# Whole tiles for the causal attention's PV products, reordered score products and fewer transposes, in a pre-norm block on 8 cores

## The chip, the cores and the metric

One Trainium2 chip, all 8 cores. Each core takes 2 of the 16 sequences and computes them whole; the cores exchange nothing. The metric is the device time of the slowest core, in microseconds (us), the median of several runs.

## What is computed

The input is 16 sequences of 512 tokens with 128 features. The result is the input plus two branches of its layer norm: a causal attention with 16 heads of size 64, and a small transformer of two layers (8 heads of size 64, local attention in windows of 64, gated MLP of width 341).

```python
xn = _layernorm(x, axis=-1)
x = x + _L0_attn_ref(xn, W_qkv, b_qkv, W_out, b_out) + _L0_ffn_ref(xn, wqkv, ..., w2, b2)

def _L0_attn_ref(x, W_qkv, b_qkv, W_out, b_out):
    ...
    scores = jnp.einsum('bqhi,bkhi->bhqk', Q, K) / jnp.sqrt(jnp.float32(HEAD_SIZE))
    scores = scores + mask                       # causal
    probs = jax.nn.softmax(scores, axis=-1)
    vals = jnp.einsum('bkhi,bhqk->bqhi', V, probs)
    return vals.reshape(B, S, NUM_HEADS * HEAD_SIZE) @ W_out + b_out

def _layer(x, wqkv, qs, ksc, wo, lg, lb, w1, b1, w2, b2):   # twice
    h = shift_token(x)
    ...                                          # l2 norm of q and k, rotary, local attention
    x = x + o @ wo
    h = shift_token(x)
    mu = h.mean(-1, keepdims=True)
    var = h.var(-1, keepdims=True)
    h = (h - mu) / jnp.sqrt(var + 1e-05) * lg + lb
    ...                                          # gated MLP
    return x + h @ w2 + b2
```

## The kernel before

The work of a core is cut into tasks: `a_...` tasks belong to the causal attention, `f_...` tasks to the local transformer, `s_...` tasks split weights into a high and a low part. The string `COURSE` lists all tasks in one order, and every engine walks through that same order (`for i, task in ORDER`) and does its own part of each task. So the order on TensorE is fixed by hand; semaphores keep the engines apart. The eight PSUM banks are one ring: `played` runs through the course once while the program is built, with the durations of `STEPS` and `HOP`, and gives each task its banks; on the chip a task waits until the earlier readers of its bank are done. `STEPS` therefore sets which bank a task gets, and nothing else.

The tasks that matter here, with their lines on TensorE:

- `a_proj`, `a_v`, `f_q`, `f_k`, `f_v`, `a_out`, `f_gate`, `f_up` are triple products of split fp32 values (`product`, L1162 to L1164), each matmul with 128 columns of weights and 256 or 512 moving columns.
- `a_max` (L1214) and `f_max` (L1231, L1233) compute rough scores with bf16 halves, 64 rows at a time. VectorE takes row maxima of them (L1015 and L1032) into columns of `neg` and `negf`.
- `a_neg` and `f_neg` (L1248) turn the maxima into a row by bf16 transposes. For `f_neg` there are 8 of them, 4 tiles of 128 queries for each of 2 heads: each head's maxima stand in a column of its own, and the source is a window of `negf` that starts one column further for each, so that the wanted column is always at place 64. ScalarE copies that one row of both heads into row 64 of `local_mask` in one instruction (L852).
- `a_st`, 16 times, computes the transposed causal scores of a pair of heads into three pairs of banks. The contraction runs over 64 rows, so that the two heads use the upper and the lower half of the array. For each key block there is one product that subtracts the maxima (L1260, bf16), two with 64 moving columns that add the causal mask on the diagonal block (L1263, bf16), and three of split fp32 values (L1268). `CAUSAL_USES` says which key blocks share a bank: blocks of 512, of 384 and 128, and of 256 queries. Within a bank, the maxima and the diagonals come first and then the three products.
- `a_pv`, 32 times (2 sequences, 8 pairs, 2 heads): probabilities times values. The exponentials lie transposed in `probs` (keys on partitions), 64 columns of them are the weights, and the moving operand is 65 columns of `Va` (64 values and a one for the sum). For 4 query tiles and the key blocks up to the diagonal, that is 10 blocks in two halves of 64 queries: 20 matmuls in fp32, L1296. The halves write to partitions 0 to 63 and 64 to 127 of the bank.
- `f_st` (L1280, L1284) and `f_pv` (L1311) are the same two steps of the local attention, in blocks of 64.
- `f_var` (L1367) multiplies the squares, as weights of 128 columns in fp32, with 2 moving columns. `f_rep` (L1374), 4 times, makes a row of the 4 columns of reciprocal deviations, with 4 fp32 matmuls whose weights are one column broadcast to 128 and whose moving operand is `ident`.
- `a_ot`, `f_ot`, `f_qt`, `f_kt`, `xt` and others are groups of four fp32 transposes (`transposes`, L1169).

An fp32 matmul that is no transpose stands in the trace as two passes, each with its own load of weights.

## Time and profile before

| | |
|---|---|
| median of 3 runs | 365.98 us (365.72 to 365.99) |
| the profiled execution | 365.85 us, of which the slowest core's span is 364.0 us |
| spans of the cores | 361.3 to 364.0 us |
| granted TensorE clock, mean of each core | 0.993 to 0.998 |
| busy: TensorE, its weight loads, VectorE | 338.8, 258.7, 298.8 us |
| busy: ScalarE, GpSimd | 217.8, 132.0 us |

The profile shows one execution on its slowest core. PE is TensorE's matmuls, PEld its weight loads, DVE is VectorE, ACT ScalarE, POOL GpSimd. Matmuls overlap in the pipeline, so the duration of one is much longer than its share of the time; what counts is how far apart the starts of successive ones lie. That distance is called the pitch below. In the timeline, neighbouring instructions of one line and shape are merged into one row, so the pitch is the start of the next row less the start of this one, over the count.

### The profile page before, as it was taken

Reading aid. Unit: us, or ns where it says so; the run is one execution under the profiler, and the core shown is the slowest. Engines: PE = TensorE matmul, PEld = TensorE weight load, DVE = VectorE, ACT = ScalarE, POOL = GpSimd, SP = SyncE. Lnnn points to the kernel's source line nnn. Section 1 sums busy time; section 2 is a strip of 40 time slices with the busy share of each in tenths; the row PEclk is TensorE's granted clock in tenths of the full one; section 3 lists DMA queues with packets and bytes.
Section 4 is the critical chain, followed back from the end, with each engine's and each line's share of the span. In section 5 each row is a group of like instructions: output and inputs, shape, how many; then the busy total and the mean of one; then the engine's idle time right before and its main releaser. Section 6 shows DMA issues by size and latency. Waiting matters only on the chain.

```text
span 364.0 us, 11383 instructions; the slowest of 8 cores (361.3 to 364.0 us)
## 1 busy us (share of the span) xinstructions
PE 338.8 (93%) x4480; PEld 258.7 (71%) x4480; DVE 298.8 (82%) x948; ACT 217.8 (60%) x379; POOL 132.0 (36%) x139
## 2 busy tenths in 40 slices
PE   1699988999999999999899999999999999999993
PEld 1467776777679787777587868876796776885871
DVE  3699999996997989898897788997877889956264
ACT  3658776567557668374448865564468664554450
POOL 5157767001098771000358880000487660000100
PEclk9999999999999999999999999999999999999998
DMA  5996000000000015000000004000000004020000
GB/s 168 292 258 161 4 3 2 3 2 4 3 2 2 1 59 134 2 4 3 29 4 1 2 3 104 2 5 2 0 2 4 2 3 102 4 62 0 2 2 29
DMA packets 4723, 13.34 MB, mean 37 GB/s; under 512 B 704, under 2 KB 960, under 8 KB 4416
## 3 DMA queue, kind: packets, MB, share of 16 engines
q1 hardware_dynamic: 4672, 12.63, 13.1%
q8 instruction: 36, 0.59, 0.7%
q14 instruction: 15, 0.12, 0.1%
HBM read 8.37 MB, written 0.52 MB: 24 GB/s over the span
## 4 chain that ended last, share of the span: by engine, by line
PE 70%; DVE 13%; POOL 5%; ACT 4%; DMA 3%; issue 3%; SPq 1%; POOLq 0%; DVEq 0%; ACTq 0%
PE bank L1296 9%; PE bank L1169 8%; PE bank L1162 7%; PE bank L1163 6%; PE bank L1164 6%; PE bank L1268 6%; PE bank L1311 5%; PE bank L1284 4%; PE bank L1358 4%; PE bank L1248 3%; PE bank L1396 3%; DMA Lqkv_raw<-in_wqkv 3%; DVE bank L1015 2%; POOL rnorm L775 2%; PE bank L1280 2%
## 5 line engine op out<-in xcount | busy, mean ns | idle before, releaser
L1015 DVE CUSTOM_DVE_ANT_0 bank<-bank,const_tables 128x128 f32<-128x128 f32 (+3 forms) x128 | 58.4, 527 | 2.4 <-PE bank L1214 2.3
L773 POOL TENSOR_SCALAR ssc<-ss 128x8 f32<-128x8 f32 x32 | 12.4, 388 | 127.7 <-DVE ss L1078 126.7
L775 POOL TENSOR_TENSOR rnorm<-ssc,minus_half 128x8 f32<-128x8 f32 x32 | 53.3, 1666 | 2.7
L859 ACT ACTIVATE probs<-bank 128x512 f32<-128x512 f32 (+1 forms) x96 | 43.2, 533 | 16.3 <-PE bank L1268 15.3
L1032 DVE CUSTOM_DVE_ANT_0 bank<-bank,const_tables 128x192 f32<-128x192 f32 x128 | 41.4, 394 | 2.4 <-PE bank L1233 2.4
L1296 PEld LDWEIGHTS bank<-Va,probs 128*64 128x64 f32 x1280 | 39.0, 138 | 4.3 <-issue 3.4
L1296 PE MATMUL bank<-Va,probs 128*64 128x65 f32 x1280 | 41.8, 223 | 0.0
L1268 PE MATMUL bank<-of_pair 64*128 64x512 f32 (+3 forms) x384 | 41.5, 334 | 0.0
L866 ACT ACTIVATE lprobs<-bank 128x512 f32<-128x512 f32 x32 | 17.4, 595 | 27.3 <-PE bank L1284 27.3
L896 ACT ACTIVATE scratch<-bank 128x512 f32<-128x512 f32 x32 | 19.2, 599 | 24.2 <-PE bank L1164 12.9
L1268 PEld LDWEIGHTS bank<-of_pair 64*128 64x128 f32 x384 | 29.6, 186 | 0.7
L1071 DVE TENSOR_TENSOR scratch<-bank,rope_t 128x512 f32<-128x512 f32 x32 | 22.0, 687 | 5.6 <-ACT scratch L896 3.7
L995 DVE SCALAR_TENSOR_TENSOR of_pair<-bank,vecs,of_pair 128x512 fp32r<-128x512 f32 x32 | 22.5, 743 | 3.6 <-ACT of_pair L828 3.6
L1162 PE MATMUL bank<-Lqkv_hi,shifted_hi 128*128 128x512 f32 x48 | 23.5, 489 | 0.6 <-DVE Lqkv_lo L977 0.6
L828 ACT ACTIVATE of_pair<-bank,vecs 128x512 fp32r<-128x512 f32 x32 | 21.0, 691 | 4.7 <-PE bank L1164 4.1
L1078 DVE TENSOR_REDUCE ss<-scratch 128x8 f32<-128x512 f32 x32 | 21.6, 675 | 0.0
L780 POOL TENSOR_TENSOR scratch<-scratch 128x512 f32<-128x512 f32 x16 | 21.4, 1339 | 0.0
L765 POOL TENSOR_TENSOR lrstd<-lvar,minus_half 128x4 f32<-128x4 f32 x4 | 4.1, 1017 | 46.5 <-DVE lvar L1094 46.5
L1164 PE MATMUL bank<-Lqkv_lo,shifted_hi 128*128 128x512 f32 x48 | 19.7, 410 | 0.0
L1163 PE MATMUL bank<-Lqkv_hi,shifted_lo 128*128 128x512 f32 x48 | 19.7, 410 | 0.0
L852 ACT ACTIVATE const_tables<-bank 1x1024 bf16<-1x1024 bf16 x16 | 16.2, 1015 | 4.1 <-PE bank L1248 3.8
L1311 PE MATMUL bank<-V_shifted,lprobs 128*64 128x65 f32 x256 | 18.2, 224 | 0.1
(149 smaller groups left out, 884.8 us busy)
## 6 DMA issues: line engine op xcount, KB each, us to landing
V_shifted<-Vf SPq DMA_DIRECT2D x4, 520.0 KB, 4.6
V_shifted<-Vf SPq DMA_DIRECT2D x4, 390.0 KB, 5.9
Wqkv_raw<-in_W_qkv SPq DMA_DIRECT2D x6, 256.0 KB, 9.4
Lqkv_raw<-in_wqkv SPq DMA_DIRECT2D x2, 768.0 KB, 14.8
x_res<-in_x SPq DMA_DIRECT2D x4, 256.0 KB, 5.8
rope_t<-in_rope SPq DMA_DIRECT2D x2, 512.0 KB, 7.7
Lw_raw<-in_w SPq DMA_DIRECT2D x2, 341.0 KB, 14.5
Wout_raw<-in_W_out SPq DMA_DIRECT2D x2, 256.0 KB, 10.9
```

Source lines behind the costliest of these rows:

```text
L775: g.tensor_tensor(rnorm[s][:, :], ssc[:, :], minus_half[:, :], ALU.pow).then_inc(rnorm_ready.sem, 1)
L859: psum.raise_read(a.activation(probs[j][:, at:at + n], psum.bank(i, task, (u, j))[:, 0:n], ACT.Exp, scale=float(HEAD) ** -0.5), i, task, ( ...
L995: psum.raise_read(v.scalar_tensor_tensor(flat[1][:, :], psum.bank(i, task, m)[:, :], bqkv[:, c:c + 1], flat[0][:, :].bitcast(F32), ALU.add ...
L1015: ins = v.tensor_tensor_reduce(psum.bank(i, task, (u, j))[:, at:at + n], psum.bank(i, task, (u, j))[:, at:at + n], future[:, SEQ - n:SEQ], ...
L1032: ins = v.tensor_tensor_reduce(psum.bank(i, task, (u, j))[:, k * BAND:(k + 1) * BAND], psum.bank(i, task, (u, j))[:, k * BAND:(k + 1) * BAND],
L1162: mm(dst, left[0], right[0], start=True, stop=False)
L1163: mm(dst, left[1], right[0], start=False, stop=False)
L1164: return mm(dst, left[0], right[1], start=False, stop=True)
L1169: ins = nc.tensor.transpose(bank[:, t * P:(t + 1) * P], src(t), ident[:, :])
L1268: last = [mm(bank[j][:, at:end], K[of_k][HALF[j], tile(k)], Q[of_q][HALF[j], queries], start=False, stop=(n == len(uses) - 1 and m == 2)) ...
L1296: ins = mm(bank[part, t * (HEAD + 1):(t + 1) * (HEAD + 1)], probs[j][:, at + part.start:at + part.stop], Va[p // 2 % 2][:, k, 2 * (p % 2) ...
L1311: ins = mm(bank[HALF[b % 2], t * (HEAD + 1):(t + 1) * (HEAD + 1)], lprobs[j][:, b * BLOCK:(b + 1) * BLOCK], V[:, t, 2 * p + j, :], start=T ...
```

## The change

Five edits, none of which moves work to another engine:

1. `a_pv` takes 128 probabilities as weights instead of 64, so 10 matmuls (20 passes) instead of 20 (40 passes), written to all 128 partitions.
2. `a_st` issues, per bank, the maxima first (the short block before the long one), then the three products, and the diagonal masks last; in the bank with two key blocks, the products alternate between the blocks.
3. `negf` grows to 4 tiles of 128 columns, and the maxima of the two heads go to columns 64 and 96 of each tile. `f_neg` is 4 transposes instead of 8; ScalarE reads rows 64 and 96 of the bank with two copies instead of one.
4. `f_rep` uses transposes of the broadcast column in place of fp32 matmuls.
5. `STEPS` gets new durations and `COURSE` a new order of the same tasks.

```diff
+LOCAL_MAX_ROWS = (BLOCK, BLOCK + 32)
...
-    "a_st": [("pe", 1.06, (), (0, 1), ()), ("pe", 1.27, (), (2, 3), ()), ("pe", 0.62, (), (4, 5), ()),
+    "a_st": [("pe", 1.03, (), (0, 1), ()), ("pe", 1.02, (), (2, 3), ()), ("pe", 0.52, (), (4, 5), ()),
...
-    "a_pv": [("pe", 1.27, (), (0,), ()), ("dve", 0.6, (0,), (), (0,))],
+    "a_pv": [("pe", 1.1, (), (0,), ()), ("dve", 0.6, (0,), (), (0,))],
...
-    "f_neg": [("pe", 0.43, (), (0,), ()), ("act", 1.02, (0,), (), (0,))],
+    "f_neg": [("pe", 0.224, (), (0,), ()), ("act", 1.02, (0,), (), (0,))],
...
-    "f_rep": [("pe", 1.7, (), (0,), ()), ("dve", 0.74, (0,), (), (0,)), ("act", 0.72, (1,), (), ()),
+    "f_rep": [("pe", 0.437, (), (0,), ()), ("dve", 0.74, (0,), (), (0,)), ("act", 0.72, (1,), (), ()),
...
 COURSE = """
-norm s_qkv f_first xt f_h s_first a_proj f_q f_v f_v f_v f_k a_max f_v a_v a_proj a_v f_qt f_q a_v a_neg a_v f_kt f_k
-a_st a_max f_qt f_q a_proj s_out a_pv a_neg f_kt f_k a_pv a_st a_max f_qt a_proj f_q a_ot a_neg f_kt f_k a_pv a_pv
...
-f_st f_neg a_v out f_ot f_pv f_pv f_st a_out a_neg f_ot f_pv f_pv a_pv f_ot a_max a_ot f_wo a_st a_out f_mean a_neg
-a_pv a_pv f_var a_st f_rep a_ot a_pv a_pv f_gate a_out f_up f_up f_up a_ot f_down a_out out
+norm s_qkv f_first xt f_h a_proj s_first a_v s_out f_q f_v f_k a_v a_max a_proj f_v f_v f_qt f_q a_v f_v a_neg f_kt
+f_k a_st a_max a_proj f_qt f_q a_neg a_pv f_kt f_k a_pv a_st a_max f_qt f_q a_ot a_neg f_kt f_k a_proj a_out a_pv a_pv
...
+f_pv f_pv f_neg a_proj a_neg f_st a_v f_ot out f_pv f_pv a_max a_v f_ot a_pv f_wo a_st f_mean a_out a_ot a_pv a_neg
+f_var a_pv a_out f_rep a_st a_ot f_gate a_pv a_pv f_up f_up f_up a_out a_ot f_down a_out out
 """
...
-        negf = [sb(f"negf{b}", [P, P + 2 * TILES], BF16) for b in range(2)]
+        negf = [sb(f"negf{b}", [P, TILES * P], BF16) for b in range(2)]
...
-                    largest = psum.bank(i, task, "m")[BLOCK:BLOCK + 1, :].bitcast(BF16).rearrange("p (j b r) -> p j b r", j=2, b=BLOCKS)
-                    psum.raise_read(a.activation(local_mask[BLOCK:BLOCK + 1, :, :, :], largest, ACT.Copy), i, task, "m")
+                    for j, row in enumerate(LOCAL_MAX_ROWS):
+                        largest = psum.bank(i, task, "m")[row:row + 1, :].bitcast(BF16)[:, 0:SEQ].rearrange("p (b r) -> p b r", b=BLOCKS)
+                        ins = a.activation(local_mask[BLOCK:BLOCK + 1, j, :, :], largest, ACT.Copy)
+                    psum.raise_read(ins, i, task, "m")
...
-                                    negf[p % 2][:, BLOCK + 2 * t + j:BLOCK + 2 * t + j + 1])
+                                    negf[p % 2][:, t * P + LOCAL_MAX_ROWS[j]:t * P + LOCAL_MAX_ROWS[j] + 1])
...
-                        for j in range(1 if kind == "a_neg" else 2):
-                            src = neg[task[-1] % 2][:, t * P:(t + 1) * P] if kind == "a_neg" else negf[task[-1] % 2][:, 2 * t + j:2 * t + j + P]
-                            ins = nc.tensor.transpose(bank[:, j * SEQ + t * P:j * SEQ + (t + 1) * P], src, identb[:, :])
+                        ins = nc.tensor.transpose(bank[:, tile(t)], (neg if kind == "a_neg" else negf)[task[-1] % 2][:, tile(t)], identb[:, :])
...
                     for u, (_, _, uses) in enumerate(CAUSAL_USES):
                         bank = psum.claims(pe, i, task, [(u, j) for j in range(2)], after if u == 0 else [])
+                        for n, (k, at) in enumerate(reversed(uses)):
+                            for j in range(2):
+                                mm(bank[j][:, at:at + SEQ - k * P], minus_rows[HALF[j], :], max_rows[p % 2][HALF[j], k * P:SEQ],
+                                   start=(n == 0), stop=False)
+                        for of_k, of_q in ((0, 0), (1, 0), (0, 1)):
+                            for k, at in uses:
+                                for j in range(2):
+                                    mm(bank[j][:, at:at + SEQ - k * P], K[of_k][HALF[j], tile(k)], Q[of_q][HALF[j], k * P:SEQ],
+                                       start=False, stop=False)
                         for n, (k, at) in enumerate(uses):
-                            end, queries = at + SEQ - k * P, slice(k * P, SEQ)
-                            for j in range(2):
-                                mm(bank[j][:, at:end], minus_rows[HALF[j], :], max_rows[p % 2][HALF[j], queries], start=(n == 0), stop=False)
                             for part in range(2):
-                                for j in range(2):
-                                    mm(bank[j][:, at + part * HEAD:at + (part + 1) * HEAD], diagonal[HALF[j], part * P:(part + 1) * P],
-                                       ahead[HALF[j], :], start=False, stop=False)
-                        for n, (k, at) in enumerate(uses):
-                            end, queries = at + SEQ - k * P, slice(k * P, SEQ)
-                            for m, (of_k, of_q) in enumerate(((0, 0), (1, 0), (0, 1))):
-                                last = [mm(bank[j][:, at:end], K[of_k][HALF[j], tile(k)], Q[of_q][HALF[j], queries],
-                                           start=False, stop=(n == len(uses) - 1 and m == 2)) for j in range(2)]
+                                last = [mm(bank[j][:, at + part * HEAD:at + (part + 1) * HEAD], diagonal[HALF[j], part * P:(part + 1) * P],
+                                           ahead[HALF[j], :], start=False, stop=(n == len(uses) - 1 and part == 1)) for j in range(2)]
...
-                            for part in HALF:
-                                ins = mm(bank[part, t * (HEAD + 1):(t + 1) * (HEAD + 1)],
-                                         probs[j][:, at + part.start:at + part.stop],
-                                         Va[p // 2 % 2][:, k, 2 * (p % 2) + j, :], start=(k == 0), stop=(k == t))
+                            ins = mm(bank[:, t * (HEAD + 1):(t + 1) * (HEAD + 1)], probs[j][:, at:at + P],
+                                     Va[p // 2 % 2][:, k, 2 * (p % 2) + j, :], start=(k == 0), stop=(k == t))
...
-                        ins = mm(bank[:, tile(t)], lrstd[:, t:t + 1].broadcast_to([P, P]), ident[:, :], start=True, stop=True)
+                        ins = nc.tensor.transpose(bank[:, tile(t)], lrstd[:, t:t + 1].broadcast_to([P, P]), ident[:, :])
```

## Rows read from the trace of the kernel before

**Rows 1.** The page: TensorE's busy time, share and count; the last chain by engine.

```profile
PE 338.8 (93%) x4480; PEld 258.7 (71%) x4480; DVE 298.8 (82%) x948; ACT 217.8 (60%) x379; POOL 132.0 (36%) x139
...
PE 70%; DVE 13%; POOL 5%; ACT 4%; DMA 3%; issue 3%; SPq 1%; POOLq 0%; DVEq 0%; ACTq 0%
```

**Rows 2.** Busy time by stretch: each engine's us and count, then granted clock, DMA.

```profile
100.00:200.00 100.00, 97.63 (x1317) 76.14 (x1315) 88.17 (x273) 62.75 (x113) 47.01 (x44) 1.00 0.08 22
200.00:300.00 100.00, 98.45 (x1298) 75.19 (x1297) 83.71 (x261) 63.66 (x110) 45.98 (x43) 1.00 0.05 12
```

**Rows 3.** Waits of TensorE: us in total, times, longest; the two longest.

```profile
PE bank L1169 <- POOL Va L741: 8.1, 1, 8.1
PE bank L1169 <- DVE yT L1148: 2.5, 1, 2.5
```

**Rows 4.** Groups by line and shape: count, busy us, mean ns of one, idle.

```profile
L1296 PE MATMUL bank<-Va,probs 128*64 128x65 f32 x1280 | 41.8, 223 | 0.0
...
L1296 PEld LDWEIGHTS bank<-Va,probs 128*64 128x64 f32 x1280 | 39.0, 138 | 4.3 <-issue 3.4 <-DVE neg L1015 0.4
...
L1169 PEld LDWEIGHTS bank<-ident,Oa 128*128 128x128 f32 x64 | 7.5, 141 | 1.5 <-DVE Oa L1051 0.4 <-issue 0.2
...
L1367 PEld LDWEIGHTS bank<-mean_of,ff 128*128 128x128 f32 x32 | 3.9, 191 | 0.6 <-issue 0.4
```

**Rows 5.** Timeline of TensorE, 100 to 119.6 us: start, duration, line, shape, count merged.

```profile
103.76 1.05 PE L1367 MATMUL bank<-mean_of,ff 128*128 128x2 f32 x8
104.67 0.63 PE L1169 MATMUL bank<-ident,qn 128*128 128x128 f32 x4
...
113.09 1.05 PE L1374 MATMUL bank<-ident,lrstd 128*128 128x128 f32 x8
113.98 0.60 PE L1169 MATMUL bank<-ident,qn 128*128 128x128 f32 x4
...
115.11 0.60 PE L1169 MATMUL bank<-ident,Oa 128*128 128x128 f32 x4
115.54 0.39 PE L1248 MATMUL bank<-const_tables,neg 128*128 128x128 bf16 x4
115.86 2.55 PE L1296 MATMUL bank<-Va,probs 128*64 128x65 f32 x80
118.34 0.66 PE L1169 MATMUL bank<-ident,kn 128*128 128x128 f32 x4
118.76 0.48 PE L1162 MATMUL bank<-Lqkv_hi,shifted_hi 128*128 128x512 f32 x1
119.07 0.40 PE L1163 MATMUL bank<-Lqkv_hi,shifted_lo 128*128 128x512 f32 x1
119.31 0.40 PE L1164 MATMUL bank<-Lqkv_lo,shifted_hi 128*128 128x512 f32 x1
```

**Rows 6.** The same timeline, 119.9 to 122 us: two banks of one `a_st`.

```profile
119.92 0.93 PE L1268 MATMUL bank<-of_pair 64*128 64x512 f32 x6
120.70 0.34 PE L1260 MATMUL bank<-max_rows,const_tables 64*128 64x384 bf16 x2
120.87 0.22 PE L1263 MATMUL bank<-const_tables 64*128 64x64 bf16 x4
...
121.04 1.06 PE L1268 MATMUL bank<-of_pair 64*128 64x384 f32 x12
121.94 0.29 PE L1260 MATMUL bank<-max_rows,const_tables 64*128 64x256 bf16 x2
```

**Rows 7.** The same timeline at 131 us: bf16 transposes with no change of shape behind.

```profile
130.87 0.40 PE L1248 MATMUL bank<-const_tables,neg 128*128 128x128 bf16 x4
131.10 0.60 PE L1169 MATMUL bank<-ident,Oa 128*128 128x128 f32 x4
```

**Rows 8.** ScalarE's copies by line: shortest, median and longest in ns; starts; shape.

```profile
L852 ACT ACTIVATE const_tables<-bank x16: 1015/1015/1017, 67.8 to 319.9; 1x1024 bf16<-1x1024 bf16 x16
...
L796 ACT ACTIVATE max_rows<-bank x16: 588/597/616, 29.4 to 338.4; 128x512 bf16<-128x512 bf16 x16
```

More of the change, by code:

```diff
@@ L125 @@
     "f_up": [("pe", 0.7, (), (0,), ()), ("dve", 0.66, (0,), (), (0,))],
-    "f_down": [("pe", 2.58, (), (0,), ()), ("dve", 1.49, (0,), (), (0,))],
-    "out": [("dve", 0.69, (), (), ()), ("pe", 0.43, (0,), (0,), ()), ("dve", 0.65, (1,), (), (0,))],
+    "f_down": [("pe", 2.57, (), (0,), ()), ("dve", 1.49, (0,), (), (0,))],
+    "out": [("dve", 0.69, (), (), ()), ("pe", 0.437, (0,), (0,), ()), ("dve", 0.65, (1,), (), (0,))],
     "s_qkv": [("act", 0.53, (), (), ()), ("act", 0.53, (), (), ()), ("act", 0.53, (), (), ()),
@@ L261 @@
 COURSE = """
-norm s_qkv f_first xt f_h s_first a_proj f_q f_v f_v f_v f_k a_max f_v a_v a_proj a_v f_qt f_q a_v a_neg a_v f_kt f_k
-a_st a_max f_qt f_q a_proj s_out a_pv a_neg f_kt f_k a_pv a_st a_max f_qt a_proj f_q a_ot a_neg f_kt f_k a_pv a_pv
-s_qkv a_st a_out f_qt a_max a_v f_kt a_v f_max a_ot a_pv a_pv f_max f_neg a_proj f_st f_neg f_max f_pv f_pv a_out f_st
-f_neg f_max f_ot f_pv f_pv s_gate f_st f_neg a_ot a_neg f_ot f_pv f_pv f_st norm a_out a_st f_ot f_pv f_pv f_first
-a_max f_ot f_h a_proj f_wo f_q f_v f_v f_k f_mean a_neg a_pv a_pv a_max f_var f_qt f_q a_st f_kt f_k f_v a_v a_proj
@@ L267 @@
-f_rep f_qt f_q a_ot a_neg a_pv a_pv f_kt f_k a_st a_out a_max f_qt f_q a_v f_gate f_kt f_k f_up f_up a_neg a_ot a_pv
-a_pv a_proj f_v a_out a_ot xt f_qt f_kt f_up a_out f_max s_second a_st f_max f_neg f_down f_st f_neg f_max a_pv f_pv
-f_pv f_st f_max f_neg f_ot f_pv f_pv f_st a_max f_neg f_h f_ot f_pv f_pv f_st a_proj a_v f_ot f_pv f_pv a_pv f_ot
-a_neg a_max f_wo f_q f_k a_st a_proj a_ot f_mean f_qt a_pv a_pv a_max a_neg f_var f_kt f_q f_k a_v a_v a_out f_v f_v
-f_v a_v f_rep f_qt f_q a_st f_kt f_k f_gate a_proj f_up f_qt f_q a_neg a_ot a_pv a_pv f_kt f_k a_st f_up a_max f_v
@@ L272 @@
-f_up a_out f_qt a_ot a_pv f_kt a_neg a_pv f_max a_st f_max f_neg a_proj a_out a_ot f_st f_neg f_max a_pv f_pv f_pv
-f_st f_max f_neg f_ot f_pv f_pv f_st a_max f_neg f_ot f_pv f_pv f_st f_down a_neg f_ot f_pv f_pv f_h a_proj f_ot a_v
-a_max f_wo f_q f_k a_out f_mean a_pv a_st f_var f_qt a_ot f_q a_proj a_v f_kt f_k a_neg f_rep a_pv a_pv f_qt a_out f_q
-f_gate f_kt f_k a_st f_v a_max f_qt a_ot f_q a_pv a_pv a_neg f_kt f_k a_proj a_st f_up f_up f_up a_max f_qt f_v f_kt
-f_v f_v f_max a_v a_out a_proj a_ot f_max f_neg f_down f_st f_neg f_max a_pv f_pv f_pv f_st f_max f_neg f_ot f_pv f_pv
@@ L277 @@
-f_st f_neg a_v out f_ot f_pv f_pv f_st a_out a_neg f_ot f_pv f_pv a_pv f_ot a_max a_ot f_wo a_st a_out f_mean a_neg
-a_pv a_pv f_var a_st f_rep a_ot a_pv a_pv f_gate a_out f_up f_up f_up a_ot f_down a_out out
+norm s_qkv f_first xt f_h a_proj s_first a_v s_out f_q f_v f_k a_v a_max a_proj f_v f_v f_qt f_q a_v f_v a_neg f_kt
+f_k a_st a_max a_proj f_qt f_q a_neg a_pv f_kt f_k a_pv a_st a_max f_qt f_q a_ot a_neg f_kt f_k a_proj a_out a_pv a_pv
+f_qt norm a_st f_kt a_v f_max f_max a_ot a_pv f_neg a_pv f_st f_neg f_max f_pv f_pv f_st f_max f_neg f_ot f_pv f_pv
@@ new lines @@
+s_qkv f_st f_neg f_ot f_pv f_pv s_gate f_st a_out f_ot f_pv f_pv a_max f_ot f_first f_h a_ot f_wo f_q f_v a_proj f_k
+f_mean a_v a_v a_neg f_var a_max f_qt f_q a_st a_out f_kt f_k a_neg f_rep a_proj a_pv a_pv f_qt f_q f_gate f_kt f_k
+f_up f_up s_second a_ot f_up a_v f_v a_v f_qt f_q a_st a_out f_kt f_k f_v f_v a_pv a_max a_proj f_qt f_down a_neg f_kt
+a_pv f_max a_st f_max f_neg a_ot a_pv f_st f_max f_neg a_out f_pv f_pv f_st f_max f_neg f_ot f_pv f_pv f_st a_max
+f_neg f_h f_ot f_pv f_pv f_st a_proj a_neg f_ot f_pv f_pv a_max xt f_ot f_v f_v f_wo f_q a_pv f_k a_st a_proj a_ot
@@ new lines @@
+a_pv f_qt f_q f_mean a_pv a_neg f_var f_kt f_k a_out a_ot a_st f_rep a_out f_qt f_q a_pv f_v f_kt f_k f_gate a_pv f_v
+a_max a_v f_up f_qt f_q a_proj a_neg f_kt f_k a_ot a_st a_v f_up f_up a_max a_v f_qt a_pv a_proj f_kt a_neg a_pv f_max
+a_st a_out f_max f_neg f_down f_st f_max f_neg a_ot a_pv f_pv f_pv f_st f_max f_neg f_ot f_pv f_pv f_st f_neg a_pv
+f_ot f_pv f_pv f_h f_st a_out f_ot f_pv f_pv a_max a_ot f_ot a_proj f_wo a_neg f_q a_v f_k a_st a_out f_mean a_max
+f_qt f_q f_var a_pv a_pv a_neg f_kt a_proj f_k f_v f_v f_v f_qt a_max f_q a_st a_proj a_ot a_pv f_kt f_k a_v f_v a_v
@@ L279 @@
+a_max a_neg a_pv f_qt f_q a_st f_kt f_rep f_k a_proj a_out a_ot f_gate a_pv f_qt f_up f_up a_out f_up a_neg f_kt a_pv
+f_max a_st f_max f_neg f_down a_ot f_st f_max f_neg a_pv f_pv f_pv f_st f_max f_neg f_ot f_pv f_pv f_st a_max f_ot
+f_pv f_pv f_neg a_proj a_neg f_st a_v f_ot out f_pv f_pv a_max a_v f_ot a_pv f_wo a_st f_mean a_out a_ot a_pv a_neg
+f_var a_pv a_out f_rep a_st a_ot f_gate a_pv a_pv f_up f_up f_up a_out a_ot f_down a_out out
 """
```

28 lines of the change are left out of this document (14 added, 14 removed).

## The prediction, made before the change was run

> **What bounds the kernel now.** I read the page first: TensorE is busy for 93% of the span and carries 70% of the chain that ended last [rows 1]. Then the busy time by stretch: from 100 to 300 us TensorE is busy 98% of the time, VectorE 84 to 88%, ScalarE 63% [rows 2]. Then TensorE's waits: the longest two are the start (8.1 us) and the end (2.5 us) [rows 3]; no other is above 2.3 us in total. So each microsecond that an edit adds to TensorE's stream, or takes from it, moves the end by about as much. It remains to price the stream, by pitch and not by duration: the groups by line [rows 4], then the timeline [rows 5 to 7].
>
> Pitches. Weights come first, since each pass has its own load. `f_var` has 128 columns of fp32 weights and only 2 moving columns, so nothing but the load can take time: 104.67 - 103.76 = 0.91 us for 8 passes, 0.113 each [rows 5]. `f_rep` has the same weights and 128 moving columns: 113.98 - 113.09 = 0.89 for 8, 0.111 each [rows 5]. So a pass costs the longer of its load and its stream, and **a load of 128 fp32 columns costs 0.112 us**, whatever moves behind it. A transpose has 128 columns too, but one pass and a shorter load (141 ns in the record against 191 for `f_var` [rows 4]): 115.54 - 115.11 = 0.43 for 4, 0.108 each [rows 5]. `a_pv` has 64 columns of weights, and two halves of the array run side by side: two tasks take 118.34 - 115.86 = 2.48 us for 80 passes [rows 5]. In this are about 0.10 for leaving its shape and 0.05 for a slow first pair; the rest is 2.33 for 40 pairs of passes, 0.058 a pair, 1.17 us a task.
>
> Changes of shape. Four bf16 transposes take 131.10 - 130.87 = 0.23 us ahead of others of the same shape [rows 7], and 115.86 - 115.54 = 0.32 ahead of `a_pv`'s 64 columns [rows 5]. **A change of shape costs 0.09 to 0.10.** The Trainium skill (TensorEngine Tiling (Array Packing), section Key Properties) says that changing the tiling mode drains the engine; these two groups show it, and it speaks for this change.
>
> **The change part by part**, in time of TensorE. The profiled execution took 365.85 us (span 364.0 and 1.85 around it), 0.13 under the median of 365.98; I take the sums against 365.85.
>
> (a) `a_pv` on 128 columns. Each of 32 tasks issues 20 passes with 128 fp32 columns as weights and 65 moving. The trace of before has no such pass, so it is bounded. From above by the load: 0.112, the value of `f_var` (2 moving columns) and of `f_rep` (128), between which 65 lies [rows 5]. From below by the stream alone: a transpose streams 128 fp32 columns in 0.108, so 65 take 0.055, if the load could be hidden. I take 0.112: the operand types, the columns of weights and the passes are those of `f_var` and `f_rep`, and the 64-column load of today, half as long, already fits its pair of 0.058. So a task takes 20 x 0.112 = 2.24 us in place of 1.17: +1.07, times 32 is **+34.2 us**. Today's halves load at the same time into two parts of the array; the whole tile loads the same columns one after another. There are half as many passes, each with double the load and with no partner beside it.
>
> (b) Fewer changes of shape. Counting in both courses where the array's shape changes between tasks (64 rows; 64 columns; whole; the 64x64 blocks of `f_st`): 148 before, 114 after. 34 x 0.095 = -3.2, and 16 fewer entries into the 64-column shape, each with a first pair 0.05 slower, give -0.8: **-4.0 us**.
>
> (c) `f_neg`: 4 bf16 transposes fewer in each of 16 tasks at 0.057 (0.23 / 4) [rows 7]: **-3.7 us**. VectorE's reductions keep number and size. ScalarE's one copy of 1 x 1024 takes 1.015 us; two of 1 x 512 take 0.60 each by the copy of that length [rows 8], so the row is there 0.2 us later. The new course puts `f_ot f_pv f_pv` or more between most `f_neg` and `f_st`, over 1 us of TensorE's work, so I cost it at nothing; if that cover were gone it would be 16 x 0.2 = 3 us.
>
> (d) `f_rep`: 0.89 becomes four transposes at 0.108, 0.43: -0.46, four times, **-1.8 us**. If the broadcast operand kept transposes from their short load, it would be four passes of 0.112, the same. What reads the bank is unchanged.
>
> (e) `a_st`. Its fp32 loads of 128 columns are exposed behind short matmuls. In the first bank the three pairs take 120.70 - 119.92 = 0.78 us [rows 6], where a 512-column product in steady flow takes 0.23 to 0.24 (119.31 - 119.07 [rows 5]), so 0.69 to 0.71: 0.08 is a load that did not fit behind the 64-column diagonal. In the second, six pairs take 121.94 - 121.04 = 0.90, where three of 384 columns take 3 x 0.17 (120.87 - 120.70) and three of 128 would stream in 3 x 0.055: 0.68 in all, 0.22 exposed [rows 6]. With the diagonals last, the first load of each bank lies behind the maxima's product; in the second bank, long and short alternate, so two loads of 0.11 still stick out of two streams of 0.055, half as much as now. I get 0.08 to 0.10 from each of three banks, 0.28 a task, times 16: **-4.5 us**. Bounds: -3, if what follows the last diagonal now waits for its own load, to -6, if all is hidden.
>
> (f) The new course. Each engine does the same tasks in another order, and each queue is passed by other work: POOL's and SyncE's steps keep their order among themselves, and V's shift by DMA still has several tasks before the first `f_pv`. TensorE is idle for 2.4 + 1.6 = 4 of the 200 us of [rows 2], by which rate it would be some 7 us between start and end. With a slower TensorE the others keep up more easily, which could give back up to 4 of them; an order laid for a shorter `a_pv` could cost up to 8. I take -1.
>
> The sum: 34.2 - 4.0 - 3.7 - 1.8 - 4.5 - 1 = +19.2, so 365.85 + 19.2 = **385 us**.
>
> **The rivals.**
>
> A, on the other side: the load hides. If a pass of (a) costs its stream, 0.055, a task takes 1.10 us, -0.07 x 32 = -2.2, and nothing is left against the savings: 365.85 - 2.2 - 4.0 - 3.7 - 1.8 - 4.5 = 350 us. It decides as soon as the pass costs less than 0.080: the savings of (b) to (e) are 14.0 us, or 0.44 a task, so the balance is at 1.61 us a task. For it speaks that a bf16 load is short and would hide so. Against it: `f_var` has almost no stream to hide in and still takes 0.113, and `probs` are fp32. Chance 0.08, at 345 to 356 us. In the Trainium skill (TensorE: Matmul & The Clock Gate, section Weight-path perf modes) a fast load exists for 128 columns of any type but fp32, and by the Trainium skill (TensorEngine Tiling (Array Packing), section Restrictions and Gotchas) column tiling excludes it; by the type these weights would not get it in the new shape either, and the 191 ns of `f_var`'s loads agree [rows 4].
>
> B, the two passes share what they load, or the second load overlaps more than in `f_var`: 0.112 + 0.055 for two passes, 0.084 each, 1.67 us a task: +0.50 x 32 = 16.0, less 14.0: 368 us, between 365 and 371. Against it: 4480 loads for 4480 matmuls [rows 1], and `f_var` and `f_rep` pay for each. Chance 0.04. The same page, section Back-to-back issue gap, gives about 81 ns for a matmul of 128 moving columns with its load in a sustained stream; by this 20 passes would take 1.62 us and the sum would end at no change, but the 0.111 of `f_rep` [rows 5], with just that many moving columns, does not agree.
>
> C, the new course fits badly: the order packs `a_pv` beside tasks of VectorE as if it were short, so that stretches without `a_pv` run VectorE at its limit, which today is 88% busy [rows 2]. Another 8 to 15 us, 393 to 400 us. Chance 0.06. That the edits don't do what they say (a bank read late, a saving of (b) that is not there) is worth 4 us at most, within the range.
>
> **How the numbers follow.** The forecast (0.82) is 385 us. Its own range comes from the terms: (a) at 0.108 to 0.114 is -2.6 to +1.3, (b) -1 to +3, (c) up to +3, (e) +-1.5, (f) -3 to +9; not all at once, 377 to 393. A and B below it hold 0.12 and C 0.06 above, together 0.18, so the range may leave them out: **376 to 394**. A measurement tells about 0.2%, 0.7 us, from no change. Faster is A and the edge of B, 0.09; same is a part of B, 0.01; slower 0.90.
>
> **What would show it.** L1296 with 640 passes of shape 128 x 128 instead of 1280, their loads at 190 ns instead of 138; two neighbouring `a_pv` from start to the next row's start near 4.5 us, not 2.48 (A: 2.2, B: 3.3). TensorE's busy share stays above 93%, VectorE's falls below 80%. `f_rep` near 0.43 us in 4 records, L1248 for `negf` 64 records, not 128. In `a_st`, the first bank's three product pairs at 0.70, the last at 0.35. ScalarE's L852 twice per `f_neg` at about 0.6 us. Wrong would be the forecast if L1296's pitch is under 0.10, or if TensorE shows waits above 10 us in mid-kernel.

## The result, and the profile after

The changed kernel takes 390.7 us in the median, the kernel before beside it 366.0; the ratio is 1.067, with a 95% interval of 1.065 to 1.070. It is **slower by 6.7%**, 24.6 us. (In some executions of several kernels some of the cores ran at a lower granted clock for long, and these took up to 443 us; they are in no median and no ratio here, and with them the changed kernel's median is 391.62.) The forecast was 385 us with 376 to 394 around it; the profiled execution took 390.06 us, 24.2 more than that of before.

The page: TensorE's busy time and the last chain, by engine and by line.

```profile
PE 359.4 (93%) x3760; PEld 286.5 (74%) x3760; DVE 301.2 (78%) x948; ACT 220.8 (57%) x395; POOL 131.8 (34%) x139
...
PE 80%; DVE 6%; ACT 6%; DMA 3%; issue 2%; SPq 1%; DVEq 0%; ACTq 0%
PE bank L1296 18%; PE bank L1165 8%; PE bank L1172 7%; PE bank L1166 7%; PE bank L1167 7%; PE bank L1265 6%; PE bank L1310 4%; PE bank L1285 4%; PE bank L1357 4%; DMA Wout_raw<-in_W_out 3%; PE bank L1395 3%; PE bank L1217 2%; PE bank L1249 2%; PE bank L1260 2%; PE bank L1281 2%
```

Against [rows 1], TensorE has 720 matmuls fewer and is busy 20.6 us longer; the other engines work about as long as before (at most 3 us more) in a longer span. `a_pv` (L1296) alone is 18% of the chain. The groups by line and shape, and the timeline of TensorE where two `a_pv` stand side by side and where `f_rep` (L1373) stands:

```profile
L1296 PE MATMUL bank<-Va,probs 128*128 128x65 f32 x640 | 75.3, 274 | 0.0
L1296 PEld LDWEIGHTS bank<-Va,probs 128*128 128x128 f32 x640 | 74.4, 192 | 1.8 <-issue 0.7
```

```profile
197.05 0.65 PE L1373 MATMUL bank<-ident,lrstd 128*128 128x128 f32 x4
197.46 0.47 PE L1165 MATMUL bank<-OaT_hi,Wout_hi 128*128 128x512 f32 x1
...
273.10 4.66 PE L1296 MATMUL bank<-Va,probs 128*128 128x65 f32 x40
277.59 0.39 PE L1249 MATMUL bank<-const_tables,neg 128*128 128x128 bf16 x4
```

Where [rows 4] had 1280 passes, busy for 41.8 us, and loads of 138 ns, there are now 640, busy for 75.3 us, with loads of 192 ns. Two tasks take 277.59 - 273.10 = 4.49 us where they took 2.48 [rows 5]: 40 passes at 0.112. `f_rep` takes 0.41 us instead of 0.89.

The busy time by stretch: first of the kernel after, then the first two stretches of before, which [rows 2] don't have.

```profile
0.00:25.00 25.00, 10.26 (x43) 7.61 (x43) 14.38 (x35) 12.05 (x21) 7.30 (x24) 1.00 0.84 240
25.00:100.00 75.00, 69.36 (x778) 55.56 (x779) 64.39 (x223) 44.64 (x82) 30.16 (x28) 0.98 0.10 29
100.00:200.00 100.00, 98.99 (x1040) 79.53 (x1038) 83.73 (x251) 63.19 (x116) 46.63 (x44) 1.00 0.08 21
200.00:300.00 100.00, 99.58 (x1029) 79.44 (x1028) 82.21 (x269) 58.51 (x104) 39.18 (x37) 1.00 0.09 20
```

```profile
0.00:25.00 25.00, 13.20 (x48) 9.34 (x48) 15.61 (x41) 12.01 (x21) 9.14 (x25) 1.00 0.82 240
25.00:100.00 75.00, 71.71 (x997) 54.96 (x996) 69.85 (x240) 50.99 (x90) 28.85 (x27) 1.00 0.13 29
```

From 100 to 300 us TensorE is now idle 1.4 us, against 3.9 in [rows 2]: it bounds the kernel more than before, and what it executes costs its full price. In the first 100 us it is busy 5.3 us less. The first `a_st` shows the delay on every core: it starts at 28.4 to 31.2 us before and at 32.5 to 34.1 us after, though one `a_v` less stands ahead of it. The timelines of ScalarE and of TensorE there, on the slowest core:

```profile
18.85 1.15 ACT L811 ACTIVATE Wout_hi<-Wout_raw 128x512 fp32r<-128x512 f32 x2 [1.96 <-DMA Wout_raw<-in_W_out]
```

ScalarE on core 1 of the same execution:

```profile
18.48 1.15 ACT L811 ACTIVATE Wout_hi<-Wout_raw 128x512 fp32r<-128x512 f32 x2
```

TensorE on the slowest core, and its busy time and granted clock in a stretch of it:

```profile
19.78 0.51 PE L1217 MATMUL bank<-of_pair 64*128 64x128 bf16 x6
23.68 0.40 PE L1217 MATMUL bank<-of_pair 64*128 64x512 bf16 x2 [3.39 <-DVE scratch L1077]
25.30 0.70 PE L1165 MATMUL bank<-xT_hi,Wqkv_hi 128*128 128x512 f32 x1 [1.22 <-ACT Va L837]
25.80 0.63 PE L1166 MATMUL bank<-xT_hi,Wqkv_lo 128*128 128x512 f32 x1
26.23 0.63 PE L1167 MATMUL bank<-xT_lo,Wqkv_hi 128*128 128x512 f32 x1
```

```profile
25.50:28.80 3.30, 3.30 (x9) 2.53 (x9) 3.30 (x15) 1.31 (x2) 3.05 (x4) 0.50 0.65 261
```

The new course splits the output weights (`s_out`) ahead of ScalarE's and VectorE's part of the first `f_q`. VectorE's part of the split comes next (1.29 us), then the first `f_q`, and TensorE waits 3.4 us for it. Behind this and one more pause of 1.2 us the granted clock is 0.50 from 25.4 to 28.8 us, 1.2 GHz, the lower of the two levels: a product of 512 columns starts 0.43 us after the last (26.23 - 25.80), not 0.23.

The eight cores differ here. ScalarE waits for the transfer of the output weights on this core (1.96 us) and on core 3 (0.6 us); on the six others, as in core 1's row, it is late by itself and finds them there. The long pause is this core's alone (core 1: 1.3 and 1.2 us), and after the clock has first risen it falls again on three cores only (3, 4 and 7). Yet the first `a_st` is late on all eight. On core 1 the clock rose at 17.2 us and stayed up, much as on that core before the change (17.7), and its first `a_st` starts at 33.2 us, not at 29.1. Common to all is the order of work: ScalarE starts to split the first layer's weights, which now stand behind `a_proj`, at 14.7 to 17.3 us instead of 10.8 to 14.4, and then has `s_out` as well.

Last, one `a_st` in the timeline: after, then the first and the following row of one before.

```profile
194.26 0.39 PE L1260 MATMUL bank<-max_rows,const_tables 64*128 64x512 bf16 x2
194.30 1.04 PE L1265 MATMUL bank<-of_pair 64*128 64x512 f32 x6
195.19 0.23 PE L1269 MATMUL bank<-const_tables 64*128 64x64 bf16 x4
195.26 0.38 PE L1260 MATMUL bank<-max_rows,const_tables 64*128 64x128 bf16 x4
195.34 1.11 PE L1265 MATMUL bank<-of_pair 64*128 64x384 f32 x12
...
196.89 0.23 PE L1269 MATMUL bank<-const_tables 64*128 64x64 bf16 x4
197.05 0.65 PE L1373 MATMUL bank<-ident,lrstd 128*128 128x128 f32 x4
```

```profile
119.64 0.39 PE L1260 MATMUL bank<-max_rows,const_tables 64*128 64x512 bf16 x2
...
122.65 0.50 PE L1162 MATMUL bank<-OaT_hi,Wout_hi 128*128 128x512 f32 x1
```

2.79 us instead of 3.01: the reordering saves 0.22 a task. (The first product's row now begins right behind the maxima's, since its load is ready; it still streams behind them.)

### The profile page after: what moved, and what is told of

Same layout as the page of the kernel before. It is cut to its first block, busy times and chain, and to the rows that moved or that the text cites. A ratio compares the mean times of both kernels' runs of the same rounds, so it can differ in the third digit from the quotient of the medians.

```text
span 388.3 us, 9961 instructions; the slowest of 8 cores (386.9 to 388.3 us)
## 1 busy us (share of the span) xinstructions
PE 359.4 (93%) x3760; PEld 286.5 (74%) x3760; DVE 301.2 (78%) x948; ACT 220.8 (57%) x395; POOL 131.8 (34%) x139
## 4 chain that ended last, share of the span: by engine, by line
PE 80%; DVE 6%; ACT 6%; DMA 3%; issue 2%; SPq 1%; DVEq 0%; ACTq 0%
PE bank L1296 18%; PE bank L1165 8%; PE bank L1172 7%; PE bank L1166 7%; PE bank L1167 7%; PE bank L1265 6%; PE bank L1310 4%; PE bank L1285 4%; PE bank L1357 4%; DMA Wout_raw<-in_W_out 3%; PE bank L1395 3%; PE bank L1217 2%; PE bank L1249 2%; PE bank L1260 2%; PE bank L1281 2%
## 5 line engine op out<-in xcount | busy, mean ns | idle before, releaser
L1296 PEld LDWEIGHTS bank<-Va,probs 128*128 128x128 f32 x640 | 74.4, 192 | 1.8 <-issue 0.7
L1296 PE MATMUL bank<-Va,probs 128*128 128x65 f32 x640 | 75.3, 274 | 0.0
L862 ACT ACTIVATE probs<-bank 128x512 f32<-128x512 f32 (+1 forms) x96 | 42.9, 535 | 17.7 <-PE bank L1269 17.5
L1265 PE MATMUL bank<-of_pair 64*128 64x384 f32 (+3 forms) x384 | 44.0, 347 | 0.0
L1265 PEld LDWEIGHTS bank<-of_pair 64*128 64x128 f32 x384 | 30.8, 187 | 1.1
L1165 PE MATMUL bank<-Lqkv_hi,shifted_hi 128*128 128x512 f32 x48 | 22.6, 470 | 1.2 <-DVE Lqkv_lo L980 1.2
L854 ACT ACTIVATE const_tables<-bank 1x512 bf16<-1x512 bf16 x32 | 18.8, 588 | 4.0 <-PE bank L1249 3.4
L1048 DVE RECIPROCAL rec_a<-bank 128x4 f32<-128x4 f32 x32 | 5.7, 179 | 18.7 <-PE bank L1296 18.4
L797 ACT ACTIVATE max_rows<-bank 128x512 bf16<-128x512 bf16 x16 | 9.5, 597 | 17.0 <-PE bank L1249 17.0
## 6 DMA issues: line engine op xcount, KB each, us to landing
Lqkv_raw<-in_wqkv SPq DMA_DIRECT2D x2, 768.0 KB, 10.8
Lw_raw<-in_w SPq DMA_DIRECT2D x2, 341.0 KB, 14.7
```

The costliest lines, as they stand in the source:

```text
L862: psum.raise_read(a.activation(probs[j][:, at:at + n], psum.bank(i, task, (u, j))[:, 0:n], ACT.Exp, scale=float(HEAD) ** -0.5), i, task, ( ...
L1165: mm(dst, left[0], right[0], start=True, stop=False)
L1265: mm(bank[j][:, at:at + SEQ - k * P], K[of_k][HALF[j], tile(k)], Q[of_q][HALF[j], k * P:SEQ], start=False, stop=False)
L1296: ins = mm(bank[:, t * (HEAD + 1):(t + 1) * (HEAD + 1)], probs[j][:, at:at + P], Va[p // 2 % 2][:, k, 2 * (p % 2) + j, :], start=(k == 0), ...
```

## The experiments

The theory: a pass of `a_pv` costs the load of its 128 columns, and that is the whole loss. Its rivals: the new course causes the loss, or each fp32 pass on the whole array has a fixed price. Besides, 5 us beyond the forecast were to be explained. Each time below comes with its ratio to the kernel before on the same chip.

| kernel | median us | ratio (95% interval) |
|---|---|---|
| the changed kernel | 390.7 | 1.067 (1.065 to 1.070) |
| whole tiles alone, old course (`pv_only`) | 393.8 | 1.075 (1.073 to 1.078) |
| the other edits alone, old course (`rest_only`) | 363.4 | 0.992 (0.990 to 0.993) |
| all edits, old course (`all_old_course`) | 389.4 | 1.062 (1.060 to 1.065) |
| changed kernel, `s_out` later (`sout_later`) | 389.4 | 1.063 (1.061 to 1.065) |
| changed kernel, `a_pv` in halves (`halves_back`) | 364.4 | 0.993 (0.991 to 0.996) |
| all edits, old course, fp32r (`r_whole_old`) | 364.3 | 0.993 (0.991 to 0.995) |
| before with VectorE lightened (`light_before`) | 366.5 | 0.998 (0.997 to 1.000) |
| `rest_only` with VectorE lightened (`light_rest`) | 363.1 | 0.989 (0.987 to 0.991) |
| 96 columns in 6 of 20 passes (`narrow_load`) | 386.3 | 1.054 (1.049 to 1.059) |
| double stream in 12 of 20 passes (`double_stream`) | 391.4 | one execution |
| fp32r, new course, `s_out` later (`r_new_course`) | 361.4 | 0.985 (0.982 to 0.988) |
| halves, new course, `s_out` later (`halves_sout`) | 362.7 | 0.989 (0.987 to 0.991) |

**One part of the change alone.** Four kernels. `pv_only`:

```diff
-                            for part in HALF:
-                                ins = mm(bank[part, t * (HEAD + 1):(t + 1) * (HEAD + 1)],
-                                         probs[j][:, at + part.start:at + part.stop],
+                            ins = mm(bank[:, t * (HEAD + 1):(t + 1) * (HEAD + 1)], probs[j][:, at:at + P],
                                      Va[p // 2 % 2][:, k, 2 * (p % 2) + j, :], start=(k == 0), stop=(k == t))
```

> The kernel before with one edit: a_pv multiplies whole tiles of 128 queries; course, banks and everything else as before. The load theory (a pass costs its load of 128 fp32 columns, 0.112 us): 32 x (2.24 - 1.17) = +34.2 us, less 22 changes of shape fewer in this course (126 against 148) at 0.095 and 16 slow first pairs at 0.05, -2.9: 366 + 31 = 397 us. The rival, that the loss of the changed kernel comes from its new course and not from a_pv: a_pv at about its stream, 366 - 2 - 3 = 361 us.

Measured: 27.3 us slower, where 31 were expected. In TensorE's timeline the 32 `a_pv`, each from its start to the start of the next task, grow from 40.1 to 72.0 us, +31.9; the others shrink by 4.6. Of this, 1.9 is idle time of TensorE between the first `a_st` and the last `a_out` (7.7 to 5.8 us); the rest is changes of shape and waits that the trace does not separate. The course is not the cause: in the old one, whole tiles cost even more than the whole change does. `rest_only` is the changed kernel with `a_pv`, course and durations of before.

> The kernel before with the other edits and without whole tiles in a_pv, in the old course: score products reordered, f_neg with 4 transposes, f_rep by transposes. By the prices of the prediction -3.7 (f_neg), -1.8 (f_rep), -4.5 (a_st; -3.7 by the pitches of the changed kernel's trace): 366 - 9.2 to 10 = 356 to 357 us. The rival, that these savings do not reach the end because another engine holds it: 361 us or more.

Measured: only 3.1 us faster, a third of what was expected. That was the surprise. `all_old_course` is the changed kernel with course and durations of before.

> All edits of the changed kernel, but with the course and the durations (so the banks) of before. If the course costs the 5 us by which the changed kernel missed the forecast of 385: 385 to 387 us, though it has 12 changes of shape more than the new course (1.1 us). The rival, that the course is neutral and a term of the sum was mis-sized: 390 us or more.

Measured: 389.4, 22.9 more than before. The other edits bring 4.4 us here (against `pv_only`; 4.7 by the ratios), so again half their price, and by the ratios the new course costs 1.8 us against the old one (0.5 to 3), though it has 12 changes of shape fewer. On average over the cores, the first `a_st` starts 2.2 us later than in the old course (33.3 against 31.1), and from there to the last `a_out` the new course is 1.3 us shorter. `sout_later`:

```diff
-norm s_qkv f_first xt f_h a_proj s_first a_v s_out f_q f_v f_k a_v a_max a_proj f_v f_v f_qt f_q a_v f_v a_neg f_kt
-f_k a_st a_max a_proj f_qt f_q a_neg a_pv f_kt f_k a_pv a_st a_max f_qt f_q a_ot a_neg f_kt f_k a_proj a_out a_pv a_pv
+norm s_qkv f_first xt f_h a_proj s_first a_v f_q f_v f_k a_v a_max a_proj f_v f_v f_qt f_q a_v f_v a_neg f_kt
+f_k a_st a_max a_proj s_out f_qt f_q a_neg a_pv f_kt f_k a_pv a_st a_max f_qt f_q a_ot a_neg f_kt f_k a_proj a_out a_pv a_pv
```

> The changed kernel with one task moved in its course: s_out, the split of the output weights, behind the second a_proj after a_st instead of ahead of the first f_q. In the changed kernel ScalarE waits there for the DMA of these weights until 18.9 us, everything behind it is late, TensorE stands still from 20.1 to 23.7 us and then runs at half its clock to 28.8 us. If that is the course's cost: 3 to 5 us less, 386 to 387 us, and no such gap. The rival, that the start waits for something else as long: no change, 390 to 391 us.

Measured: a ratio of 1.063 against 1.067, 1.7 us less. The pause of 3.4 us is gone and the first `a_st` starts at 31.6 us on average, not 33.3, but only half of what was priced comes back: the price was read from the slowest core, which alone had that pause. The rest of the delay is likely the first layer's weights, which ScalarE still splits behind `a_proj`: the first `f_q` starts at 17.7 us on average in both kernels, at 15.8 in `all_old_course`. That split was not moved back in any run.

**Halves again.** `halves_back` undoes the first edit in the changed kernel.

> The changed kernel with one edit undone: a_pv again in halves of 64 queries; new course and all else kept. Measured so far: a_pv took 31 us more of TensorE's stream in the changed kernel. Load theory: 391 - 34.2 and, as the new course was laid for whole tiles and now has 161 changes of shape against 114, + 47 x 0.095 + 26 x 0.05 = 5.8: 362 to 363 us, if no other engine then holds the stream; with waits as in the run of the other edits alone up to 368 us. The rival, that the loss lies in the new course: 380 us or more.

Measured: 364.4 us, 27.1 less than the changed kernel by the ratios, and 0.7% faster than before (0.4 to 0.9%). With this and `pv_only`, the loss stands and falls with that one statement in both courses.

**Load or stream.** `narrow_load` and `double_stream` change `a_pv` in the changed kernel, the first its weights, the second its moving columns:

```diff
-                            ins = mm(bank[:, t * (HEAD + 1):(t + 1) * (HEAD + 1)], probs[j][:, at:at + P],
+                            m = 96 if 0 < k < t else P
+                            ins = mm(bank[0:m, t * (HEAD + 1):(t + 1) * (HEAD + 1)], probs[j][:, at:at + m],
                                      Va[p // 2 % 2][:, k, 2 * (p % 2) + j, :], start=(k == 0), stop=(k == t))
```

> The changed kernel, but 3 of the 10 matmuls of each a_pv (the middle key blocks of the last two query tiles) take 96 columns of probabilities instead of 128; their last 32 queries miss these keys. The moving columns stay 65. Load theory: those 6 passes cost 0.75 of 0.112, 0.084 each, so a task is 0.17 us shorter, 5.4 us in all: 385 us. A fixed price of 0.112 for any fp32 pass on the whole array, whatever its columns: no change, 390 to 391 us.

```diff
+                            V, W = Va[p // 2 % 2][:, k, 2 * (p % 2) + j, :], probs[j][:, at:at + P]
+                            if t == TILES - 1:
+                                ins = mm(bank[:, t * (HEAD + 1):(t + 1) * (HEAD + 1)], W, V, start=(k == 0), stop=(k == t))
+                            else:
+                                twice = bank[:, :].rearrange("p (s n) -> p s n", s=2)[:, :, t * (HEAD + 1):(t + 1) * (HEAD + 1)]
+                                ins = mm(twice, W, V.unsqueeze(1).broadcast_to([P, 2, HEAD + 1]), start=(k == 0), stop=(k == t))
```

> The changed kernel, but 6 of the 10 matmuls of each a_pv (query tiles 0 to 2) stream their 65 columns of Va twice, 130 moving columns, the second copy into unused columns of the bank; the weights stay 128 columns. The result is the same. Load theory: the stream of 130 columns, 0.110, still lies behind the load of 0.112: pitch 0.112 as before, a_pv at 2.24 us, 390 to 391 us. Stream theory: 12 passes at least 0.055 longer, 0.66 a task, 21 us in all: 411 us.

The groups by line and shape of `narrow_load` and its timeline at two neighbouring `a_pv`; then the timeline of `double_stream`:

```profile
L1297 PEld LDWEIGHTS bank<-Va,probs 128*128 128x128 f32 x448 | 58.1, 192 | 1.8 <-issue 0.7
...
L1297 PEld LDWEIGHTS bank<-Va,probs 128*96 128x96 f32 x192 | 21.5, 165 | 0.0
```

```profile
270.59 4.34 PE L1297 MATMUL bank<-Va,probs 128*128 128x65 f32 x40
274.76 0.39 PE L1249 MATMUL bank<-const_tables,neg 128*128 128x128 bf16 x4
```

```profile
274.72 1.58 PE L1301 MATMUL bank<-Va,probs 128*128 128x130 f32 x12
276.14 1.00 PE L1298 MATMUL bank<-Va,probs 128*128 128x65 f32 x8
276.98 1.56 PE L1301 MATMUL bank<-Va,probs 128*128 128x130 f32 x12
```

The products that `narrow_load` leaves out make its result wrong in places, but only its time is read here. A quarter off the weights of 12 of 40 passes takes 4.49 - (274.76 - 270.59) = 0.32 us off two tasks, 0.027 a pass: 0.085 for 96 columns against 0.112 for 128, in proportion. From the first `a_st` to the last `a_out`, TensorE's timeline is 4.8 to 5.1 us shorter on each of the 8 cores, where 5.4 were expected. Twice the moving columns in 24 of 40 passes change nothing: one task from start to start, 276.98 - 274.72 = 2.26 us, where 0.66 more would be due if the stream counted, and all `a_pv` together 71.2 us in both kernels. (130 fp32 columns stream in 0.11 us by `f_down`'s 0.44 for 512, an estimate, so this stream just fits behind the load; a longer one was not tried.) Both rivals fall: **the load is the price**, and neither the stream nor the number of passes alone is. The Trainium skill (TensorE: Matmul & The Clock Gate, section LDWEIGHTS) gives a load's time in ns as about its columns over 1.2, whatever the rows; as an estimate from that, 80 ns for 96 and 107 for 128. The pitches above are 5 ns longer each.

**Where the other savings went.** From the first `a_st` (31 us) to the last `a_out` (356 us), `rest_only` gains 3.2 to 3.5 us on every core, and what lies ahead of it differs by -0.7 to +2.9 us from core to core. TensorE's own price fell by 0.22 in each of 16 `a_st` and 16 `f_neg` and by 0.48 in 4 `f_rep`, 9.0 us in all. So 5.6 us are given back in the middle, the same on each core. Taken task by task, each from its start to the next one's, `f_neg`, `a_st` and `f_rep` are 2.6, 2.9 and 1.5 us shorter together, and all others 3.7 us longer. The suspect was VectorE's load [rows 2]. The pair `light_before`, `light_rest` takes the same half of the reductions away from both kernels:

```diff
-                            for k in range(2):
+                            for k in range(1):
                                 t = 2 * u + k
```

> The kernel before, with half of VectorE's row maxima in f_max left out (64 reductions of 0.39 us, 25 us of VectorE; the maxima of every second tile of queries are not taken). It is the base for light_rest. TensorE's stream is unchanged; what falls is its waiting for others: 1 to 6 us less than before, 360 to 365 us.

> The other edits alone in the old course (rest_only), with the same half of f_max's reductions left out. rest_only brought 3.1 us, though TensorE's stream lost some 7. Theory: VectorE, 88% busy between 100 and 200 us, takes the rest back by waits; then with VectorE lightened the edits bring 6 to 8 us against light_before. The rival, that the missing microseconds are lost on TensorE itself or at the start and have nothing to do with VectorE: 3 to 4 us against light_before.

Measured: 3.4 us between the two medians, and 3.2 on average over the cores in the middle, against 3.3 without the lightening. With VectorE at 84 and 79% in the two stretches of [rows 2], not 88 and 84%, the edits bring no more, and `light_before` itself is within 0.2% of before, where 1 to 6 us less were expected. So the missing microseconds do not hang on VectorE's share of busy time. What is left is read from the same tasks in both timelines, place by place. TensorE and ScalarE of `rest_only`:

```profile
154.63 0.40 PE L1249 MATMUL bank<-const_tables,negf 128*128 128x128 bf16 x4
154.88 0.66 PE L1172 MATMUL bank<-ident,Of 128*128 128x128 f32 x4
155.60 0.24 PE L1312 MATMUL bank<-V_shifted,lprobs 128*64 128x65 f32 x1
```

```profile
154.37 1.09 ACT L869 ACTIVATE lprobs<-bank 128x512 f32<-128x512 f32 x2 [2.45 <-PE bank L1285]
```

The same place before the change, TensorE and ScalarE:

```profile
154.88 0.62 PE L1248 MATMUL bank<-const_tables,negf 128*128 128x128 bf16 x8
155.34 0.61 PE L1169 MATMUL bank<-ident,Of 128*128 128x128 f32 x4
155.88 0.27 PE L1311 MATMUL bank<-V_shifted,lprobs 128*64 128x65 f32 x1
```

```profile
154.62 1.08 ACT L866 ACTIVATE lprobs<-bank 128x512 f32<-128x512 f32 x2 [2.69 <-PE bank L1284]
```

`f_neg` falls from 0.46 to 0.25, and the `f_ot` behind it grows from 0.54 to 0.72. In both kernels `f_pv` starts 0.14 to 0.18 us after ScalarE's exponentials end (155.60 against 154.37 + 1.09; 155.88 against 154.62 + 1.08). Before, TensorE's transposes just covered the exponentials; now it arrives early and waits. The timelines show some fifteen such places, 3.1 us together: -0.22 at an `f_neg` or `a_st`, and +0.14 to +0.35 within a few tasks, ahead of `f_ot` (VectorE's scaling), `a_neg` (its maxima), `f_kt` (GpSimd's product: +0.35 and +0.28 behind the first `f_rep` and `f_gate`), `f_pv` (exponentials), and others such as three `a_pv` for which the trace names no releaser. At least one is a wait for a busy engine: 0.23 us at an `f_max` whose bank VectorE, at work on reductions without a pause, frees late; it is gone with VectorE lightened, and 13 of the others stay. `all_old_course` shows 11 such places, 9 at the same tasks. None stands ahead of an `f_st`, so ScalarE's second copy in `f_neg`, which the prediction priced at up to 3 us, costs nothing there. All this is read from the traces; that a shorter chain at these places would bring the rest was not tried.

**If the load can't be hidden, halve the number of loads.** `r_whole_old` and `r_new_course` keep whole tiles and make the operands fp32r, which needs one pass per matmul:

```diff
-        Va = [sb(f"Va{b}", [P, TILES, 4, HEAD + 1]) for b in range(2)]
+        Va = [sb(f"Va{b}", [P, TILES, 4, HEAD + 2], F32R) for b in range(2)]
...
-        probs = [sb(f"probs{b}", [P, 1280]) for b in range(2)]
+        probs = [sb(f"probs{b}", [P, 1280], F32R) for b in range(2)]
```

> All edits in the old course, and probs and Va of a_pv as fp32r (rounded, one pass per matmul instead of two), with 66 columns of Va instead of 65. The columns of weights per pass stay 128, the passes halve. Load theory: 10 passes of 0.112, a_pv at 1.1 us instead of 2.24, 32 x -1.12 = -36 us against the same kernel in fp32 (389.5): 354 us, and up to 360 where VectorE holds the stream. A stream theory (time goes by moving columns, 27 ns a pass) would give 0.3 us a task and 340 us or less. The probabilities and values lose their low bits.

> The changed kernel with probs and Va of a_pv in fp32r (one pass per matmul, 66 columns of Va) and with s_out moved back, in the new course. Here a_pv really takes 1.1 us, the figure by which the new course was laid. In the old course the same edit took TensorE's a_pv from 71.9 to 38.0 us, but the whole only from 389.5 to about 365, with 10 us turned into waits in the middle. If these waits belong to the old order: 356 to 360 us. The rival, that VectorE's 300 us of work set a floor in any order: 363 to 365 us. The probabilities and values lose their low bits.

Measured: `a_pv` falls from 71.9 to 38.0 us of TensorE's timeline in the old course and is at 36.7 in the new; two neighbouring tasks of `r_new_course`:

```profile
253.87 2.40 PE L1296 MATMUL bank<-Va,probs 128*128 128x66 f32 x20
256.10 0.40 PE L1249 MATMUL bank<-const_tables,neg 128*128 128x128 bf16 x4
```

2.23 us for 20 passes, 0.112 each, exactly as in fp32, though a moving column costs half (0.23 us for 512 in `product`, whose operands are fp32r, 0.44 in `f_down`, whose are fp32): the load once more. But the whole ends at 364.3 us in the old course, 10 above the 354 expected, and at 361.4 in the new. Two things lie between. The first is the granted clock. Spans and mean clocks of two cores of `r_whole_old`, and core 4 in one stretch:

```profile
core 0: 357.2 us, clock 0.995
core 4: 362.3 us, clock 0.978
```

```profile
66.40:69.80 3.40, 3.40 (x21) 2.63 (x21) 3.23 (x16) 1.54 (x3) 0.00 (x0) 0.50 0.00 0
```

In mid-kernel, cores 2, 3 and 4 are granted 1.2 GHz in two or three stretches of 3.4 to 6.8 us, and from the first `a_st` to the last `a_out` they take 321.6 to 324.9 us; the five other cores keep the upper level there and take 319.4 to 319.6. In `r_new_course` every core has two or three such stretches. From 46 to 66.4 us, ahead of the fall, core 4 had TensorE busy for 17.2 of 20.4 us, and core 0 too, whose clock did not fall: what sets it off is not shown. The second is waits: on those five cores the middle is 29.1 us shorter than in `all_old_course`, while `a_pv` fell by 34.1; TensorE's idle time grew by 4.5 (8.6 to 13.2). In the new course it is 9.2 to 9.8, some 3.5 less than in the old, where in fp32 the two courses differ by 0.6 (8.0 and 8.6), and the middle takes 316.9 to 318.6 us in spite of the clock. So the order matters more once TensorE is cheaper, and the rival of a floor at 363 to 365 us, set by VectorE, falls.

**The best of both.** `halves_sout` has all edits but whole tiles, and `s_out` as in `sout_later`.

> The changed kernel with a_pv in halves again and s_out moved back behind the second a_proj: all edits but whole tiles, in the new course, without its slow start. halves_back took 364.4 us, with TensorE 99% busy from 100 to 300 us but only 68 of the 75 us before. If the start is what it lost by s_out: 1.5 to 3 us less, 361.5 to 363 us, faster than any so far. The rival, that the start is set by the course as a whole: 364 to 365 us.

Measured: 362.7 us, 1.1% faster than before (0.9 to 1.4%) with the same arithmetic in `a_pv`; `r_new_course` is at 0.985 (0.982 to 0.988) but gives up the low bits of probabilities and values. Both beat the two kernels compared here.

## Why the prediction was right, and where it missed

**(a) whole tiles: right.** 0.112 a pass and 2.24 us a task were forecast, 0.112 and 2.24 measured (4.49 for two). The value was taken from `f_var` and `f_rep`, and `narrow_load` and `double_stream` show why it held: the pitch follows the columns of weights and not the moving ones. The sum of (a) and (b), +30.2, came out at +31.1 for the `a_pv` themselves in the changed kernel (40.1 to 71.2); with what (b) and vanishing waits save elsewhere, `pv_only` shows 27.3 in the old course, where 31 were expected. (b) alone was not measured.

**(c), (d), (e), the savings: the step that failed.** The prediction costed them at -3.7, -1.8 and -4.5, -10.0 in all, by its rule that each microsecond taken from TensorE's stream moves the end by about as much. Their own prices were nearly right: -0.22 for each `f_neg` (0.23 forecast), -0.48 for `f_rep` (0.46), -0.22 for each `a_st` (0.28; of three banks, each saves 0.06 to 0.08 and not 0.08 to 0.10). What reached the end was 3.1 us alone and 4.4 to 4.8 beside whole tiles. Term (c) looked for cover only ahead of `f_st`, where it holds, and did not see that the 8 transposes of `f_neg`, and likewise the time of `a_st` and `f_rep`, were themselves cover, for ScalarE's exponentials, VectorE's scaling and GpSimd's product.

**(f), the new course: the sign was wrong.** Forecast -1, measured +1.8 by the ratios (+1.3 by the medians, 390.7 against 389.4), the 12 changes of shape fewer included. The middle is better, as foreseen: 1.4 us idle from 100 to 300 us. The start is worse, in part by `s_out`: `sout_later` returns 1.7 us of it. The prediction did not read the start of the course, where the two splits of weights stand.

**The sum.** In ratios times 366, whole tiles with (b) cost 27.6 us where the terms gave 30.2, the other edits bring 4.7 where they gave 10.0, and the new course costs 1.8 where they gave -1: 24.6 in place of 19.2. The first miss offsets half of the second, so the 5.4 us by which the forecast was low are less than the error in its terms; this much of its nearness is luck.

**The rivals.** A (the load hides, 350 us) and B (368 us) are out by the 0.112 of each pass, and `narrow_load` shows that it is the load's. C, a misfit of the course, was given the wrong place: not VectorE at its limit, which is 84 and 82% busy in the two stretches, but the splits of weights at the start, and about 2 us and not 8 to 15. That the other engines keep up more easily is shown by `pv_only`, in the 1.9 us of idle time that are gone.
